# Linear attention by keys times queries first, with its place in TensorE's order, in a fused cross-attention kernel

### Which function is being tuned?

```python
# first layer
qn = layer_norm(Q, ln_q_g, ln_q_b)
q, k, v = heads(qn @ Wq + bq), heads(KV @ Wk + bk), heads(KV @ Wv + bv)
x = Q + merge(softmax(q @ k.T / sqrt(16)) @ v) @ Wo + bo
x = x + silu(layer_norm(x, ln_ff_g, ln_ff_b) @ W1 + b1) @ W2 + b2
# second layer, key = value = the context
Q_phi = elu(x)
K_phi = elu(key)
KV = einsum('bnd,bne->bde', K_phi, value)
Z = 1.0 / (einsum('bnd,bd->bn', Q_phi, K_phi.sum(axis=1)) + 1e-6)
attn = einsum('bnd,bde->bne', Q_phi, KV) * Z[..., None]
out = layer_norm(x + attn, gamma, beta)
```

### What does the change do?

The second layer's linear attention is associated the other way: `mixing` multiplies the keys (120 rows) by the transposed queries to a 120x256 product in stage e, and `linear_attention` multiplies that by the context. `linear_state` and its state go. The keys are kept transposed, made from the context's transpose in PSUM, in a ring of four batches. In TensorE's list the whole first up block stands ahead of `mixing`, and `mixing` ahead of the key/value projection; the maxima's transpose moves between the two tiles of the first down block. The order of the score banks in `scores_T`, and some steps of ScalarE, VectorE and GpSimd, move with it.

```diff
-        cs = sb("cs", [LK, 2, D])
+        cs = sb("cs", [LK, 4, D])
...
-        k_phi = sb("k_phi", [LK, D])
+        k_phi = sb("k_phi", [P, 4, KD, LK])
...
-        kp_hi, kp_lo = sb("kp_hi", [LK, D], F32R), sb("kp_lo", [LK, D], F32R)
-        kv_hi, kv_lo = sb("kv_hi", [P, 2, KD, KVW], F32R), sb("kv_lo", [P, 2, KD, KVW], F32R)
+        kp_hi, kp_lo = sb("kp_hi", [P, KD, LK], F32R), sb("kp_lo", [P, KD, LK], F32R)
+        mix_hi, mix_lo = sb("mix_hi", [LK, LQ], F32R), sb("mix_lo", [LK, LQ], F32R)
...
+        def t_bank(p):
+            return (0, 2, 3, 1)[p % 4]
...
+            def mixing(e):
+
+                pe.wait_ge(qpT_split, done(e))
+                pe.wait_ge(kp_split, done(e))
+                split_mm(X[0:LK, 1, LQ:2 * LQ], lambda c, s: (kp_hi, kp_lo)[s][:, c],
+                         lambda c, m: (qpT_hi, qpT_lo)[m][:, c], KD).then_inc(mix_ps, 1)
...
             def linear_attention(e, b, tiles=range(QT)):
-                pe.wait_ge(qpT_split, done(e) + (tiles[0] if is_last(e) else 0))
-                pe.wait_ge(kv_split, done(e, KD))
+                pe.wait_ge(mix_split, done(e) + (tiles[0] if is_last(e) else 0))
+                pe.wait_ge(c_split, done(e))
...
                 for t in tiles:
-                    split_mm(S[:, 2 + t, 0:KVW], lambda c, s: (qpT_hi, qpT_lo)[s][:, c, t * P:(t + 1) * P],
-                             lambda c, m: (kv_hi, kv_lo)[m][:, e.slot, c], KD).then_inc(la_ps, 1)
+                    split_mm(S[:, 2 + t, 0:KVW], lambda _, s: (mix_hi, mix_lo)[s][:, t * P:(t + 1) * P],
+                             lambda _, m: (c_hi, c_lo)[m][:, e.slot], 1).then_inc(la_ps, 1)
...
-            def linear_state(b, d, f):
-                pe.wait_ge(kp_split, done(b))
-                pe.wait_ge(c_split, done(b))
...
-                for c in range(KD):
-                    split_mm(X[:, 2 + c, 0:KVW], lambda _, s: (kp_hi, kp_lo)[s][:, c * P:(c + 1) * P],
-                             lambda _, m: (c_hi, c_lo)[m][:, b.slot], 1).then_inc(kv_ps, 1)
...
             def scores_T(a, b, p):
...
-                    if b is not None:
-                        pe.wait_ge(hT_split, done(b))
+                if p == 3 and b is not None:
+                    pe.wait_ge(hT_split, done(b))
...
             def period(pe, g, f, a, b, d, e):
...
                     if e is not None:
                         q_phi_columns(e, a)
-                    up(0, [0])
+                    up(0)
+                    if e is not None:
+                        mixing(e)
                     project_kv(f, a, b)
                     if e is not None:
                         linear_attention(e, b)
-                    up(0, [1])
                     k_columns(f, a, e)
                     up(1, [0])
                 if a is not None:
...
                     scores(a, b, e, 0, 0)
+                up(1, [1])
...
+                if a is not None:
                     scores(a, b, e, 0, 1)
-                up(1, [1])
...
                 up(3)
-                down(0)
+                down(0, [0])
                 if a is not None:
                     max_columns(a)
+                down(0, [1])
...
-                if b is not None:
-                    linear_state(b, d, f)
                 if a is not None:
                     for p in range(4):
                         scores_T(a, b, p)
...
         def _(act):
...
+                def keys_exp():
+
+                    act.wait_ge(cT_split, done(f))
+                    wait(act, kp_split, number(f) - 3)
+                    nc.scalar.activation(k_phi[:, ring(f)], X[:, 0, 0:KD * LK].rearrange("p (k q) -> p k q", k=KD),
+                                         ACT.Relu, scale=-1.0).then_inc(c_mined, 1)
+                    act.wait_ge(c_mined, done(f))
+                    nc.scalar.activation(k_phi[:, ring(f)], k_phi[:, ring(f)], ACT.Exp, scale=-1.0).then_inc(c_exped, 1)
...
+                def mixed_high():
+                    act.wait_ge(mix_ps, done(e))
+                    wait(act, la_ps, QT * number(e))
+                    nc.scalar.copy(mix_hi[:], X[0:LK, 1, LQ:2 * LQ]).then_inc(mix_hid, 1)
...
+                if f is not None and b is not None:
+                    keys_exp()
...
+                if e is not None and not is_last(d):
+                    gate(0)
+                    mixed_high()
+                if b is not None and e is not None:
+                    attended_high()
...
-                if b is not None:
-                    wait(act, la_ps, QT * (number(b) - 1))
-                    for c in range(KD):
-                        act.wait_ge(kv_ps, done(b, KD, c + 1))
-                        nc.scalar.copy(kv_hi[:, b.slot, c], X[:, 2 + c, 0:KVW]).then_inc(kv_hid, 1)
...
         def _(dve):
...
+                def keys_elu():
+                    dve.wait_ge(c_exped, done(f))
+                    V.scalar_tensor_tensor(out=k_phi[:, ring(f)].rearrange("p k q -> p (k q)"),
+                                           in0=k_phi[:, ring(f)].rearrange("p k q -> p (k q)"), scalar=-1.0,
+                                           in1=X[:, 0, 0:KD * LK], op0=ALU.add, op1=ALU.max).then_inc(k_phi_set, 1)
...
                 if b is not None:
                     attention_out(b)
...
                 if e is not None:
-                    residual_out(e)
+                    dve.wait_ge(mix_hid, done(e))
+                    lo_part(mix_lo[:], X[0:LK, 1, LQ:2 * LQ], mix_hi[:]).then_inc(mix_split, 1)
+                if f is not None and b is not None:
+                    keys_elu()
...
                 if d is not None and not is_last(d):
                     hidden(d, 0)
+                if e is not None:
+                    residual_out(e)
...
-                if b is not None:
-                    dve.wait_ge(kv_hid, done(b, KD))
-                    for c in range(KD):
-                        lo_part(kv_lo[:, b.slot, c], X[:, 2 + c, 0:KVW], kv_hi[:, b.slot, c]).then_inc(kv_split, 1)
```

More of the change, by code:

```diff
@@ L18, in number, with ring @@
     return 2 * b.half + b.slot
+def ring(b):
+    return number(b) % 4
 def done(b, per=1, k=None):
@@ L51, in build @@
     SCALE = float(DH) ** -0.5
-    assert QT == 2 and KD == 2 and B % 2 == 0 and B >= 10 and QT * D == BANK and SCALE == 0.25
+    assert QT == 2 and KD == 2 and B % 4 == 0 and B >= 16 and QT * D == BANK and SCALE == 0.25
     es = ExitStack()
@@ L152, in build @@
         x_loaded = [sem(f"x_loaded{i}") for i in range(2)]
-        c_loaded = [sem(f"c_loaded{i}") for i in range(2)]
+        c_loaded = [sem(f"c_loaded{i}") for i in range(4)]
         q_stacked, k_stacked, max_stacked, stored = (sem(n) for n in ("q_stacked", "k_stacked", "max_stacked", "stored"))
-        xT_ps, cT_ps, q_ps, k_ps, kv_rows_ps, kv_ps, s_ps, maxT_ps, st_ps, pv_ps = (
-            sem(n) for n in ("xT_ps", "cT_ps", "q_ps", "k_ps", "kv_rows_ps", "kv_ps", "s_ps", "maxT_ps", "st_ps", "pv_ps"))
+        xT_ps, cT_ps, q_ps, k_ps, kv_rows_ps, mix_ps, s_ps, maxT_ps, st_ps, pv_ps = (
+            sem(n) for n in ("xT_ps", "cT_ps", "q_ps", "k_ps", "kv_rows_ps", "mix_ps", "s_ps", "maxT_ps", "st_ps", "pv_ps"))
         wo_ps, hT_ps, f1_ps, f2_ps, qpT_ps, la_ps = (
             sem(n) for n in ("wo_ps", "hT_ps", "f1_ps", "f2_ps", "qpT_ps", "la_ps"))
-        xT_hid, cT_hid, q_hid, k_hid, k_copied, v_copied, c_exped, kv_hid, probs_set, att_set = (
-            sem(n) for n in ("xT_hid", "cT_hid", "q_hid", "k_hid", "k_copied", "v_copied", "c_exped", "kv_hid", "probs_set",
+        xT_hid, cT_hid, q_hid, k_hid, k_copied, v_copied, c_exped, mix_hid, probs_set, att_set = (
+            sem(n) for n in ("xT_hid", "cT_hid", "q_hid", "k_hid", "k_copied", "v_copied", "c_exped", "mix_hid", "probs_set",
                              "att_set"))
@@ L232, in load_c @@
             def load_c(b):
[L233 to L236, removed]
+                for sem_ in (cT_ps, c_split):
+                    wait(sp, sem_, number(b) - 3)
+                sp.dma_start(cs[:, ring(b)], ctx[bass.ds(number(b), 1)].rearrange("b k d -> k (b d)")
+                             ).then_inc(c_loaded[ring(b)], 16)
             def load_weight(dst, w, sem_):
@@ L376, in context_columns @@
             def context_columns(f, a, d, e):
-                pe.wait_ge(c_loaded[f.slot], 16 * (f.half + 1))
+                pe.wait_ge(c_loaded[ring(f)], 16 * (number(f) // 4 + 1))
                 if e is not None:
@@ L382, in context_columns @@
                 elif a is not None:
-                    pe.wait_ge(cT_split, done(a))
+                    pe.wait_ge(k_phi_set, done(a))
                 for k in range(KD):
-                    last = nc.tensor.transpose(X[:, 0, k * LK:(k + 1) * LK], cs[:, f.slot, k * P:(k + 1) * P],
+                    last = nc.tensor.transpose(X[:, 0, k * LK:(k + 1) * LK], cs[:, ring(f), k * P:(k + 1) * P],
                                                ident[0:LK, 0:LK])
@@ L390, in q_phi_columns @@
                 pe.wait_ge(q_phi_set, done(e, QT))
```

(101 more changed lines are left out.)

22 lines of the change are left out of this document (12 added, 10 removed).

### What does the profiler show before the change?

How to read it: one execution, slowest core, us unless ns; L and a number is a source line. 1 busy time by engine, 2 the same in 40 slices (tenths; PEclk the granted TensorE clock), 3 DMA queues, 4 the chain that set the end, 5 groups by cost and what they waited for, 6 DMA issues and landing times.

```text
span 884.0 us, 21173 instructions
## 1 busy us (share of the span) xinstructions
PE 846.3 (96%) x7230; PEld 769.3 (87%) x7230; DVE 712.8 (81%) x1637; ACT 552.6 (63%) x1232; POOL 604.1 (68%) x949
## 2 busy tenths in 40 slices
PE   7769999999999999999999999999999999998985
PEld 4548999999999999999999999999999999998885
DVE  4668888888888888888888888888888888887765
ACT  4546666667666666666666676666666766665541
POOL 9235467766767777677767767766776776776765
PEclk9799999999999999999999999999999999999998
DMA  8413333433234333423333343233343323333001
GB/s 224 88 49 69 55 75 77 84 73 77 65 59 80 71 84 73 83 66 66 69 73 79 73 85 72 63 66 77 75 85 72 79 64 61 75 72 68 14 2 36
DMA packets 57680, 63.64 MB, mean 72 GB/s; under 512 B 8035, under 2 KB 45029, under 8 KB 57574
## 3 DMA queue, kind: packets, MB, share of 16 engines
q1 hardware_dynamic: 56870, 61.51, 33.3%
q10 hardware_dynamic: 704, 0.79, 0.7%
HBM read 15.87 MB, written 8.39 MB: 27 GB/s over the span
## 4 chain that ended last, share of the span: by engine, by line
PE 90%; DVE 4%; DMA 2%; issue 2%; ACT 1%; POOL 1%; SPq 1%; POOLq 0%; DVEq 0%; ACTq 0%
PE X L529 19%; PE X L439 19%; PE X L327 17%; PE S L545 7%; PE X L561 7%; PE S L455 6%; PE S L327 5%; PE X L369 4%; PE S L369 2%; PE X L385 1%; DMA k_stack<-k_hi 1%; SPq L295 1%; PE X L467 1%; DVE neg_max L947 0%; POOL a_lo L1284 0%
## 5 line engine op out<-in xcount | busy, mean ns | idle before, releaser
L1284 POOL TENSOR_TENSOR a_lo<-act_f,a_hi 128x512 fp32r<-128x512 f32 x124 | 159.3, 1296 | 82.8 <-ACT a_hi L705 82.8
L840 ACT ACTIVATE probs_all<-S 120x512 f32<-120x512 f32 x256 | 138.0, 599 | 32.1 <-PE S L545 32.1
L439 PE MATMUL X<-hT_lo,w_hi 128*128 128x256 f32 x512 | 150.8, 294 | 1.4 <-DVE S L982 1.4
L947 DVE TENSOR_REDUCE neg_max<-S 128x8 f32<-128x960 f32 x128 | 141.3, 1147 | 7.8 <-PE S L455 6.4
L529 PE MATMUL X<-w_lo,a_hi 128*128 128x256 f32 x512 | 145.5, 284 | 2.1 <-POOL a_lo L1284 1.5
L439 PE MATMUL X<-hT_hi,w_lo 128*128 128x256 f32 x512 | 142.8, 279 | 0.0
L439 PE MATMUL X<-hT_hi,w_hi 128*128 128x256 f32 x512 | 142.8, 279 | 0.0
L529 PE MATMUL X<-w_hi,a_lo 128*128 128x256 f32 x512 | 142.7, 279 | 0.0
L529 PE MATMUL X<-w_hi,a_hi 128*128 128x256 f32 x512 | 142.7, 279 | 0.0
L711 ACT ACTIVATE late<-X 128x512 f32<-128x512 f32 x128 | 75.8, 592 | 99.7 <-PE X L439 99.7
L955 DVE SCALAR_TENSOR_TENSOR act_f<-late,X 128x512 f32<-128x512 f32 x128 | 87.2, 682 | 32.4 <-ACT late L711 30.8
(11 more groups left out here) (168 smaller groups left out, 2373.7 us busy)
## 6 DMA issues: line engine op xcount, KB each, us to landing
q_stack<-q_hi SPq DMA_DIRECT2D x62, 256.0 KB, 5.5
xs<-in_x_dram SPq DMA_DIRECT2D x32, 256.0 KB, 2.7
q_stack<-q_lo SPq DMA_DIRECT2D x31, 256.0 KB, 6.9
out_dram<-x_tiles SPq DMA_DIRECT2D x31, 256.0 KB, 2.1
k_stack<-k_hi SPq DMA_DIRECT2D x128, 60.0 KB, 2.5
cs<-in_ctx_dram SPq DMA_DIRECT2D x32, 120.0 KB, 2.1
k_stack<-k_lo SPq DMA_DIRECT2D x64, 60.0 KB, 2.6
act_f<-in_L_xattn_W_dram SPq DMA_DIRECT2D x1, 1024.0 KB, 5.1
```

The costliest lines, as they stand in the source:

```text
L439: last = nc.tensor.matmul(o, (w1_hi, w1_lo)[s][:, c, m * P:(m + 1) * P], (hT_hi, hT_lo)[v][:, c], start=(n == 0), stop=(n == len(parts) - 1))
L840: nc.scalar.activation(probs[:, 2 * p:2 * p + 2], S[0:LK, p % 4].rearrange("k (h q) -> k h q", h=2), ACT.Exp).then_inc(probs_set, 1)
L947: V.tensor_reduce(neg_max[:, :, t].rearrange("p (a m) -> p m a", a=2)[:, pairs], S[:].rearrange("p b n -> p (b n)").rearrange("p (m n) -> ...
L1284: G.tensor_tensor(a_lo[:, u], act_f[:, u], a_hi[:, u].bitcast(F32), ALU.subtract).then_inc(a_split, 1)
```

### What were the times without the change?

| what | value |
|---|---|
| median of 3 runs | 887.82 us (887.31 to 889.61) |
| the profiled execution's own time | 885.75 us |
| its span in the profile | 884.0 us |
| TensorE matmuls, busy | 846.3 us (96%), 7230 instructions |
| VectorE, busy | 712.8 us (81%) |
| ScalarE, busy | 552.6 us (63%) |
| GpSimd, busy | 604.1 us (68%) |
| granted clock of TensorE, mean | 0.987 of full speed |

### Did it help?

The edit hardly moved the run time (-0.40%).

The changed kernel takes 883.84 us (median of 7 runs, 882.52 to 885.9); the kernel before, in runs beside it, 887.31 us (886.37 to 889.61). The ratio is 0.9960, 95% interval 0.9946 to 0.9975: 3.5 us faster, where 17 us were forecast. The profiled execution of the changed kernel took 884.75 us, with a span of 883.0 us. In what follows the up and the down blocks are the two matrix products of the feed-forward, a slot is the time from one matmul's start to the next one's, and the fill and the drain are the stretches before and after the regular periods.

A forecast was written before the change was run, and what follows sets the result against it. TensorE was taken to bound the kernel: 887.8 - 23.4 (matmuls) + 6 (new wait) + 1 (series at the end) - 1 (earlier maxima's transpose) = 870.4, say 870 us, 8 times in 10 between 861 and 881.

The forecast's parts named there:

- Matmuls leave, at 0.12 us each: TensorE, per batch: state's six matmuls go (0.73 us), second product halves (0.71 us), new product costs that again; net 0.73 us.
- The new product waits 0.2 us for the low part of the transposed queries: TensorE, behind the up block ending at 454.12: low part ends at 454.28; about 0.2 us in some 30 batches, 6 us.
- Behind it the key/value projection hides the split of the product: TensorE, after keys times queries: the key/value projection covers the product's split; no time was added for it.
- A slot (from one matmul's start to the next one's) stays what it was: TensorE matmuls: each costs its start-to-start of 0.12 us, read from the kernel before and used for the changed one.
- The maxima's transpose comes sooner, for about 1 us: TensorE: the transpose comes six matmuls earlier, so the copies behind it start sooner; about 1 us gained.
- All 32 batches gain alike: Whole kernel: the net 0.73 us per batch was multiplied by 32, for 23.4 us.
- the series at the end: End of the kernel: the additional product, copy and low part stand in series, costing about 1 us.
- The strongest way to slower: New product through TensorE, ScalarE, VectorE: late engines make TensorE wait 1 us more per batch, about 900 us; slower 0.07.

### Why was the prediction wrong?

The forecast was 870 us, between 861 and 881; the time is 883.84 us. The direction was right, the size not: -17.4 us were summed, -3.5 us came. The sum counted a net 0.73 us of matmul time per batch for all 32 batches, less 0.2 us per batch for one new wait. **The main cause is that the matmul time removed was taken for time gained. Of the net 0.73 us per batch, 0.53 us after the one wait that the sum counted, only 0.21 us shortened a period in the middle of the run (25.579 to 25.367 us), since waits and longer steps came back in its place; and in the two profiled executions the fill and the drain, the stretches before and after the regular periods, lost 4.4 us where each of their batches was to gain as well.** In that middle the two products of before gave up 1.44 us per period; the new product took back 0.81 us, the first up block 0.16, the up block behind the keys' transposes 0.11, the later down blocks 0.11, and all other steps 0.04. Point by point:

- *Matmuls leave, at 0.12 us each.* The key-value state's 0.72 us and half of the second product, 0.72 us more, went as forecast. The step was right in its count of instructions and in their cost, but it took the matmul time removed for time gained.
- *The new product waits 0.2 us for the low part of the transposed queries.* Right in mechanism and nearly in size. With the high part in the place of the low part, so that this wait falls away, the kernel took 877.0 us and the period fell by 0.23 us. Of that, 0.14 us is the wait in the up block's step and 0.10 us the product's slow first matmul, which the sum lacked.
- *Behind it the key/value projection hides the split of the product.* This held: the second product starts one usual step (0.24 us) after the projection's last matmul. But the sum put nothing for what comes behind: the up block after the keys' transposes waits for ScalarE's copy of the projection's values (the copy ends at 457.80, the block starts at 457.86), since the longer second product and half an up block no longer stand in between. From the transposes' start to the block's start it is 0.243 us, and 0.132 us before: 0.11 us more per period. No run took this wait away alone.
- *A slot (from one matmul's start to the next one's) stays what it was.* The sum took the slot before for the slot after. The new tensors move the hidden activations by -1472 bytes per partition, and the matmuls' mean start-to-start went from 116.6 to 118.2 ns in the middle. That addresses do this is shown: the old kernel with 576 bytes of unused room ahead of the same tensors took 894.5 us beside 887.1, and its last down block went from 113.4 to 118.5 ns per matmul. In the new kernel it costs less: with all old addresses restored the slots were back (113.3 ns in the last down block, where the changed kernel has 118.8) and the period was 0.08 us shorter; the time, 881.6 us, is not clear of the noise.
- *The maxima's transpose comes sooner, for about 1 us.* The sign was right, the size much too small. With the transpose put back behind both tiles, the kernel took 889.9 us, 6 us more. The kernel before lost 0.13 us per period waiting for the normalised rows behind the query projection (a step of 0.25 where 0.12 is usual), and the move takes this wait away; with the transpose put back it is there again, and the shorter list also reaches the transposed scores 0.07 us before it can start them. The move has its price, too: TensorE now waits for the maxima, at the end of a VectorE list of 16.7 us with pauses of 0.8 us. With half of each reduction left out the wait of 0.1 us vanished and the period fell by 0.09 us. This is in part why the good places are worth 0.08 us of a period here and 0.22 us in the old kernel: with the old addresses restored the first tile, where TensorE waits for the maxima, grew from 0.80 to 0.86 us.
- *All 32 batches gain alike.* Wrong. Until the fifth batch the two profiled executions show a loss of 2.9 us and from the 30th to the end one of 1.5 us, the latter against a forecast of 1 us for the series at the end; the 25 periods between gain 5.4 us. In the fill TensorE's longest waits are for a transfer of the maxima, a reduction on VectorE and VectorE's transposes (between 30 and 71 us 3.0, 2.5 and 2.2 us, and 2.8, 2.7 and 2.2 us before), about as long with fewer matmuls as with more. And the granted clock between 41 and 71 us was 0.66, where it had been 0.71, 0.95 and 1.00 (in three stretches of 10 us) before. With idle stretches of the fill filled with 24 matmuls that feed nothing, it was 1.00, 0.81 and 0.68, and the kernel took 880.8 us. The kernel before has a lower clock in some executions too: of 24 of them, five with a mean clock of 0.979 or less took 888.9 to 891.4 us, and 15 at 0.984 or more took 885.2 to 888.1 us; its profiled one is of the latter, at 0.987, while the changed kernel's seven all lie at 0.976 to 0.982. So the lower clock of the fill likely costs the changed kernel some 3 us, which is argued and not shown, and the 4.4 us hold for this pair of executions: by the medians, 3.5 us in all, the fill and the drain lose about 1.9 us (an estimate). At the end the new product runs at the lower clock (0.50 granted), 12 matmuls from 871.97 to 874.44 us in series.

The Trainium skill says in "TensorE: Matmul & The Clock Gate", section "What's actually happening", that the throttled clock is the default and activity releases it. The kernel with the 24 added matmuls agrees: 0.66 became 1.00 in the first stretch.

The strongest way to slower that was named, a late chain from the new product through ScalarE and VectorE that costs 1 us in each batch, did not come: the wait ahead of the second product is zero mid-run (its first matmul, at 456.90, stands 0.24 us after the projection's last start, that projection's usual step).

### What carries over to other kernels?

When matmuls leave a list that runs almost without gaps, follow each step behind them to the next thing it waits for; the list of the second engine (here VectorE, 16.7 of 25.4 us between two hand-overs) soon becomes the bound, and then only what lies off its stretch counts. Count a gain per period only for the periods that are bound by that engine, and leave fill and drain out of it. A change of tensor sizes moves every tensor behind it, so compare the start-to-start of one untouched block in both traces before you credit or blame the order.

### What did the runs show of the hardware?

The start-to-start of the same fp32 matmuls (128x128 by 256 columns) depends on where their operands lie: 113.3 to 113.4 ns in one placing and 118.5 to 118.8 ns in the others, at the full granted clock. The Trainium skill, "TensorE: Matmul & The Clock Gate", section "Back-to-back issue gap", gives columns / 2.4 + 2.5 ns for an isolated matmul, 109 ns here as an estimate, and says that in a stream weight loads help to set the spacing. All of these runs lie above that, and which addresses are good was not tried beyond these three placings.
